# An adaLN block with a gated linear recurrence: the phase sums, the recurrence steps and the sum of squares placed elsewhere in the step order

**Trace summary.** One profiled execution on the slowest core, in us unless ns is written; L12 is line 12 of the kernel. 1 busy time (PEld: TensorE's weight loads), 2 busy tenths in 40 slices (PEclk: granted clock), 3 DMA queues, 4 the chain that ended last, 5 costly groups with the idle time before them and its releaser, 6 DMA issues.

```text
span 2230.6 us, 27136 instructions
## 1 busy us (share of the span) xinstructions
PE 1996.0 (89%) x9186; PEld 1104.0 (49%) x9186; DVE 1548.1 (69%) x2448; ACT 1119.4 (50%) x1754; POOL 407.1 (18%) x393
## 2 busy tenths in 40 slices
PE   5651799999999999999999999999999999999997
PEld 4531345545454545545454545545454545555554
DVE  6869785858667685858677685858677685858632
ACT  5674736445363636445363636445363636454331
POOL 3322111111112111111211111111211111111211
PEclk9565999999999999999999999999999999999998
DMA  6411122323132232323132232323132322323233
GB/s 216 135 56 30 57 46 78 57 57 67 45 85 56 60 62 75 56 56 75 43 79 56 66 56 75 56 59 73 40 88 51 75 48 75 56 56 57 48 57 57
DMA packets 72040, 147.45 MB, mean 66 GB/s; under 512 B 8513, under 2 KB 16705, under 8 KB 72002
## 3 DMA queue, kind: packets, MB, share of 16 engines
q0 software_dynamic: 24832, 75.51, 18.8%
q1 hardware_dynamic: 47170, 71.46, 9.3%
HBM read 54.67 MB, written 33.55 MB: 40 GB/s over the span
## 4 chain that ended last, share of the span: by engine, by line
PE 68%; DVE 8%; ACT 7%; issue 5%; DMA 4%; POOL 0%; ACTq 0%; POOLq 0%; DVEq 0%
PE PG L448 17%; PE Y L458 16%; PE PU L448 15%; PE PX L313 10%; PE PX L390 7%; DMA hid<-sqr 4%; ACT ev L581 3%; DVE xs L1056 2%; PE PX L471 2%; DVE hb L1081 1%; ACT ra L623 1%; PE PX L364 1%; DVE ra L1048 1%; DVE rd L1045 1%; DVE xri L1035 1%
## 5 line engine op out<-in xcount | busy, mean ns | idle before, releaser
L458 PE MATMUL Y<-wpr,hr 128*128 128x512 f32 x2048 | 566.0, 418 | 0.0
L448 PE MATMUL PG<-h,wgu 128*128 128x512 f16 x2048 | 505.0, 389 | 3.6 <-DVE h L939 2.5
L448 PE MATMUL PU<-h,wgu 128*128 128x512 f16 x2048 | 493.0, 384 | 0.0
L458 PEld LDWEIGHTS Y<-wpr,hr 128*128 128x128 f32 x2048 | 385.1, 189 | 104.6
L689 ACT ACTIVATE hid<-PG 128x512 f32<-128x512 f32 x256 | 152.0, 594 | 503.2 <-PE PG L448 502.3
L696 ACT ACTIVATE hr<-hb 128x512 fp32r<-128x512 f32 x256 | 161.2, 630 | 390.8 <-DVE hb L1081 390.4
L1081 DVE SCALAR_TENSOR_TENSOR hb<-PU,hid 128x512 f32<-128x512 f32 x256 | 176.2, 688 | 254.1 <-PE PU L448 254.0
L448 PEld LDWEIGHTS PU<-h,wgu 128*128 128x128 bf16 x2048 | 203.5, 99 | 245.6 <-issue 18.7
L448 PEld LDWEIGHTS PG<-h,wgu 128*128 128x128 bf16 x2048 | 184.1, 100 | 260.7 <-issue 68.9
L313 PE MATMUL PX<-wout,xs 128*128 128x512 f16 x768 | 206.4, 435 | 83.6 <-DVE xs L1056 83.6
L1227 POOL TENSOR_TENSOR tick<-tick 128x1 f32<-128x1 f32 x112 | 53.5, 478 | 935.8 <-ACT sqr L701 935.8
(11 more groups left out here) (164 smaller groups left out, 2415.3 us busy)
## 6 DMA issues: line engine op xcount, KB each, us to landing
hid<-sqr POOLq DMA_DIRECT2D x112, 512.0 KB, 4.5
z<-in_L_attn_x_dram SPq DMA_DIRECT2D x32, 512.0 KB, 4.0
x1n<-in_L_attn_x_dram SPq DMA_DIRECT2D x32, 512.0 KB, 4.1
out_dram<-x1n SPq DMA_DIRECT2D x32, 512.0 KB, 2.8
sqr<-in_L_ffn_w_gate_up_dram SPq DMA_DIRECT2D x32, 256.0 KB, 3.7
out_dram<-yb POOLq DMA_DIRECT2D x16, 512.0 KB, 5.7
out_dram<-ev POOLq DMA_DIRECT2D x16, 512.0 KB, 7.5
sqr<-in_L_ffn_w_proj_dram SPq DMA_DIRECT2D x16, 256.0 KB, 3.1
```

The lines of the kernel that those rows point to most:

```text
L448: last = mm(bank[:, :], wgu[:, k, up * H + hm * P:up * H + (hm + 1) * P], h2[:, p, k, :], start=k == p == 0, stop=k == KD - 1 and p == 1)
L458: last = mm(Y[j][:, :], hr[:, hm % 4, p, j * P:(j + 1) * P], wpr[:, hm, :], start=hm == p == 0, stop=hm == HM - 1 and p == 1)
```

**Timings so far.**

| quantity | before |
|---|---|
| time, median of 3 (lowest to highest) | 2232.04 us (2227.62 to 2237.14) |
| time of the profiled execution | 2232.28 us |
| its span | 2230.6 us |
| TensorE matmuls busy | 1996.0 us (89%) |
| VectorE busy | 1548.1 us (69%) |
| ScalarE busy | 1119.4 us (50%) |
| GpSimd busy | 407.1 us (18%) |
| mean granted TensorE clock | 0.934 of full speed |
| chain that ended last | PE 68%, DVE 8%, ACT 7%, issue 5%, DMA 4% |

**Reference program.**

```python
h = _layernorm(x, axis=-1) * (1 + ca) + sa
x = x + ga * rglru_forward(h, ...)
h = _layernorm(x, axis=-1) * (1 + cb) + sb
x = x + gb * ffn(h, w_gate_up, w_proj)

def rglru_forward(x, ...):
    x_h = jnp.einsum('bsd,dh->bsh', x, W_in) + b_in
    gate_x = jax.nn.sigmoid(block_diag_linear(x_h, Wg_x, bg_x))
    gate_a = jax.nn.sigmoid(block_diag_linear(x_h, Wg_a, bg_a))
    log_a = -8.0 * gate_a * jax.nn.softplus(a_real_param)
    log_a_imag = a_imag_param * gate_a
    a_re, a_im = exp(log_a) * cos(log_a_imag), exp(log_a) * sin(log_a_imag)
    # xr, xi: the halves of x_h, each times gate_x and sqrt(1 - exp(2 * log_a))
    # complex linear recurrence h[t] = a[t] * h[t-1] + x[t] along the sequence
    hr, hi = associative_scan(...)
    return jnp.einsum('bsh,hd->bsd', concatenate([hr, hi]), W_out) + b_out

def ffn(x, w_gate_up, w_proj):          # hidden width 2048, ternary weights
    gate, up = jnp.split(jnp.einsum('bsd,hd->bsh', x, ternary(w_gate_up)), 2, axis=-1)
    h = silu(gate) * up
    return jnp.einsum('bsh,dh->bsd', h * rsqrt(mean(h * h) + eps), ternary(w_proj))
```

**Patch.** Five things are placed elsewhere. The phase sums (`sum_phase`), which stood at the end of step 15, stand in step 14, one half before `hidden_lo` and the other with the rounding (`round_phase`) after it; the difference goes to `rg` instead of `rb` and no longer waits for `q_ready`. The steps of the recurrence stand one step earlier from `root_gain` on, and the split of the state in steps 9 and 10 instead of 11. ScalarE's part of it (`denominator`, `magnitude`, `split_state`) moves along. The matmuls of `ssq` stand in step 1 between the gate and the up product instead of at the end of step 0. ScalarE writes the squares of steps 0 and 1 to `sqr` like the others; an eighth DMA per iteration carries that pair, as a plain copy into `ssum`.

```diff
--- before.py
+++ after.py
@@ -161,7 +161,7 @@
             "ln1_root", "ln2_root", "rms_root")}
 
 
-        SUMS = 16 * (HM // 2 - 1)
+        SUMS = 16 * (HM // 2)
         LN, RMS = NT + 11, 5
         Z2 = 16 * B // NT
 
@@ -488,6 +488,8 @@
                         t2(1)
                     if f:
                         gate_up(hm, 0)
+                    if prev and hm == 1:
+                        ssq()
                     if a1 and hm == 12:
                         t1(0)
                         t1(1)
@@ -520,8 +522,6 @@
                         proj(c, hm - 2, not prev)
                     if hm < 2 and prev:
                         proj(c - 1, HM - 2 + hm, False)
-                    if prev and hm == 0:
-                        ssq()
             iterations(pe, iteration)
 
 
@@ -694,12 +694,9 @@
                     if hm >= 4 or prev:
                         act.wait_ge(sg["proj_done"], n - 3)
                     A(hr[:, hm % 4, 0, :], hb[:, hm % 2, :], ACT.Copy).then_inc(sg["hid_hi"], 1)
-                    if hm == 0 and prev:
-                        act.wait_ge(sg["ssq_done"], c)
-                    if hm >= 6 and hm % 2 == 0:
-                        act.wait_ge(sg["sum_done"], SUMS * c + 16 * (hm // 2 - 2))
-                    A(sqr[:, hm % 4, :] if hm > 1 else ssum[:, hm, :], hb[:, hm % 2, :], ACT.Square)\
-                        .then_inc(sg["hid_sq"], 1)
+                    if hm % 2 == 0 and (hm >= 4 or prev):
+                        act.wait_ge(sg["sum_done"], SUMS * c + 16 * (hm // 2 - 1))
+                    A(sqr[:, hm % 4, :], hb[:, hm % 2, :], ACT.Square).then_inc(sg["hid_sq"], 1)
 
                 for hm in range(HM):
                     if i_is(i, -2):
@@ -731,7 +728,6 @@
                             e5_hi(k)
                     if a2 and hm == 0:
                         root()
-                    if a2 and hm == 1:
                         denominator()
                     if a2 and hm == 2:
                         sines()
@@ -739,9 +735,9 @@
                         hidden(hm)
                     if a2 and hm == 3:
                         cosines()
-                    if a2 and hm == 5:
+                    if a2 and hm == 4:
                         magnitude()
-                    if a2 and hm == 10:
+                    if a2 and hm == 9:
                         split_state(0)
                         split_state(1)
                     if a1 and hm == 13:
@@ -945,28 +941,27 @@
                 phase = ph[:, :, 1:SEQ + 1]
                 xr, xi = xri[:, 0:NG, :], xri[:, NG:2 * NG, :]
 
-                def sum_phase():
-
-
-                    dve.wait_ge(sg["g_free"], KD * (b + 1))
-                    for g in range(NG):
-                        V.tensor_scalar(rf[:, g, :], rb[:, g, :], 1.0, turn[:, g:g + 1], ALU.add, ALU.mult)\
-                         .then_inc(sg["turns_ready"], 1)
-                    dve.wait_ge(sg["turns_ready"], NG * (b + 1))
-                    for n, (g, bb) in enumerate(seg):
-                        V.tensor_tensor_scan(phase[:, n, :], rf[:, g, cols(bb)], rf[:, g, cols(bb)], 0.0,
+                def sum_phase(g):
+
+
+                    dve.wait_ge(sg["g_free"], KD * b + 2 * g + 2)
+                    V.tensor_scalar(rf[:, g, :], rb[:, g, :], 1.0, turn[:, g:g + 1], ALU.add, ALU.mult)\
+                     .then_inc(sg["turns_ready"], 1)
+                    dve.wait_ge(sg["turns_ready"], NG * b + g + 1)
+                    for bb in range(B):
+                        V.tensor_tensor_scan(phase[:, g * B + bb, :], rf[:, g, cols(bb)], rf[:, g, cols(bb)], 0.0,
                                              ALU.add, ALU.bypass).then_inc(sg["phase_summed"], 1)
+
+                def round_phase():
                     dve.wait_ge(sg["phase_summed"], len(seg) * (b + 1))
                     V.tensor_scalar(phase, phase, ROUND, None, ALU.add).then_inc(sg["phase_rounded"], 1)
                     dve.wait_ge(sg["phase_rounded"], b + 1)
-                    dve.wait_ge(sg["q_ready"], NG * (b + 1))
-                    V.tensor_tensor(by_seg(rb[:, :, :]), phase, ph[:, :, 0:SEQ], ALU.subtract)\
-                     .then_inc(sg["turns_off"], 1)
+                    V.tensor_tensor(by_seg(rg), phase, ph[:, :, 0:SEQ], ALU.subtract).then_inc(sg["turns_off"], 1)
 
                 def wrap_phase():
                     dve.wait_ge(sg["turns_off"], a + 1)
                     for g, bb in seg:
-                        V.tensor_tensor_scan(ph[:, g * B + bb, 1:SEQ + 1], rf[:, g, cols(bb)], rb[:, g, cols(bb)], 0.0,
+                        V.tensor_tensor_scan(ph[:, g * B + bb, 1:SEQ + 1], rf[:, g, cols(bb)], rg[:, g, cols(bb)], 0.0,
                                              ALU.add, ALU.subtract).then_inc(sg["phase_wrapped"], 1)
                     dve.wait_ge(sg["phase_wrapped"], len(seg) * (a + 1))
                     V.tensor_scalar(by_seg(rf), phase, HALF_TURN, -HALF_TURN, ALU.min, ALU.max)\
@@ -1135,6 +1130,8 @@
                         norm_apply(1, x1n, "z2_ready")
                     if f:
                         hidden(hm)
+                    if a1 and hm == 14:
+                        sum_phase(0)
                     if a1 and hm == 12:
                         split1(2)
                         split1(3)
@@ -1143,38 +1140,38 @@
                     if a2:
                         if hm == 0:
                             wrap_phase()
+                        if hm == 0:
+                            root_gain()
                         if hm == 1:
-                            root_gain()
+                            invert(0)
                         if hm == 2:
-                            invert(0)
                             invert(1)
+                            invert(2)
                         if hm == 3:
-                            invert(2)
                             invert(3)
+                            gain()
                         if hm == 4:
-                            gain()
-                        if hm == 5:
                             input_i()
                             rotate_in(0)
-                        if hm == 6:
+                        if hm == 5:
                             add_in(0)
                             rotate_in(1)
-                        if hm == 7:
+                        if hm == 6:
                             scan(0)
                             add_in(1)
+                        if hm == 7:
+                            scan(1)
                         if hm == 8:
-                            scan(1)
-                        if hm == 9:
                             rotate_out(0)
                             rotate_out(1)
+                        if hm == 9:
+                            add_out()
+                            split_state(0)
                         if hm == 10:
-                            add_out()
+                            split_state(1)
                     if a1 and hm == 10:
                         dve.wait_ge(sg["x_in"], 16 * B * (b + 1))
                         norm_stats(0, z, b, "ln1")
-                    if a2 and hm == 11:
-                        split_state(0)
-                        split_state(1)
                     if a1 and hm == 11:
                         norm_rstd(0, b, "ln1")
                         norm_polish(0, b, "ln1")
@@ -1191,8 +1188,9 @@
                     if a1 and hm == 13:
                         splitx(2)
                         splitx(3)
-                    if a1 and hm == 15:
-                        sum_phase()
+                    if a1 and hm == 14:
+                        sum_phase(1)
+                        round_phase()
             iterations(dve, iteration)
 
 
@@ -1220,12 +1218,18 @@
 
                 def add_squares(hm):
                     pool.wait_ge(sg["hid_sq"], HM * c + hm + 1)
-                    if hm > 3:
-                        pool.wait_ge(sg["sum_done"], SUMS * c + 16 * (hm // 2 - 1))
-                    if hm > 3 or prev:
-                        pool.wait_ge(sg["ticked"], (HM // 2 - 1) * c + hm // 2 - 1)
+                    if hm > 1:
+                        pool.wait_ge(sg["sum_done"], SUMS * c + 16 * (hm // 2))
+                    elif prev:
+                        pool.wait_ge(sg["ssq_done"], c)
+                    if hm > 1 or prev:
+                        pool.wait_ge(sg["ticked"], HM // 2 * c + hm // 2)
                     G.tensor_tensor(tick[:, :], tick[:, :], tick[:, :], ALU.add).then_inc(sg["ticked"], 1)
-                    G.dma_start(ssum, sqr[:, hm % 4 - 1:hm % 4 + 1, :], accum_op=ALU.add).then_inc(sg["sum_done"], 16)
+                    pair = sqr[:, hm % 4 - 1:hm % 4 + 1, :]
+                    if hm > 1:
+                        G.dma_start(ssum, pair, accum_op=ALU.add).then_inc(sg["sum_done"], 16)
+                    else:
+                        G.dma_start(ssum, pair).then_inc(sg["sum_done"], 16)
 
                 def residual(j):
```

(2 more changed lines are left out.)

**Predicted.** TensorE was taken to bound the kernel; 6.5 + 1.1 + 0.8 - 1.0 = 7.4 us an iteration over about 14 to 15 iterations gave 107 us, so 2232 - 107 = 2125 us, range 2092 to 2165.

**Effect.** New time over old: 0.9391, so faster.

| quantity | before | after |
|---|---|---|
| time, median of 4 | 2230.63 us (2227.62 to 2237.14) | 2095.55 us (2094.02 to 2097.22) |
| span of the profiled execution | 2230.6 us | 2094.7 us |
| TensorE matmuls busy | 1996.0 us | 1936.3 us |
| VectorE busy | 1548.1 us | 1555.8 us |
| mean granted TensorE clock | 0.934 | 0.959 |

After against before the ratio is 0.9391, 95% interval 0.9368 to 0.9414: 135.1 us less. The work is the same, apart from one more DMA per iteration, and yet TensorE is busy for 59.7 us less; the other 76.2 us of the 135.9 us by which the span is shorter are time in which no matmul ran (2230.6 - 1996.0 = 234.6 us before, 2094.7 - 1936.3 = 158.4 us after).

A forecast was written before the change was run, and what follows sets the result against it.

The forecast's parts named there:

- TensorE bounds the kernel: Steady iterations, about 125 us each: TensorE idle only a few microseconds, its longest wait ahead of the product with W_out.
- the wait for the split: Ahead of the product with W_out: TensorE's 4.5 us wait until VectorE split the state should go entirely.
- the wrong norm: VectorE's recurrence: the split was said to come ahead of the second norm's statistics by a whole step.
- a gate product in front: Ahead of ssq: a gate product of 1.74 us covers the 1.1 us wait for the last DMA of squares.
- The clock behind W_out: First 24 matmuls after the long wait: clock loss taken as 2.0 us on the mean, to go entirely.
- The clock behind ssq: Gate and up product after ssq: together 1.7 us slower, about half expected back, 0.8 us.
- because the small matmuls of ssq stay: At ssq: the reason given for winning back only about half of the clock loss behind it, 0.8 us.
- The charge of 1.0 us: 0.5 us for VectorE delays around step 15's hidden, 0.5 us for ScalarE waiting in step 4 for the eighth DMA.
- The rival named in the forecast: Added DMA queues, ScalarE stalls in step 4, crowded VectorE delays up products: 9.3 us cost, 2245 us; slower by over 0.5%: 0.03.

The follow-up runs named there:

- the mean square alone: Kernel before with only squares of steps 0 and 1 to sqr, an eighth DMA, and ssq in step 1 behind the gate product: 2196.33 us, ratio 0.9847.

**Why the prediction came true, and what it mis-sized.**

The time fell by 135.1 us, from 2230.63 to 2095.55 us. The forecast had the way and the mechanism right and the size too small: it stood at 2125 us, 29.5 us above the measured time, which lies only 3.6 us inside the fast end of the range (2092 to 2165 us). The main cause is that TensorE no longer stands ahead of its product with W_out until VectorE has split the state. That wait was up to 4.5 us in 15 iterations (65.8 us in all), and behind it the matmuls ran at a lower clock. With the recurrence and the split alone moved earlier the kernel took 2124.55 us, 105.8 us less than before; with only the split put back into its old step, everything else as after, it took 2170.67 us, 75.1 us more than after. The second cause is the place of ssq, the small product that sums the squares: with ssq alone put back it took 2133.91 us, 38.4 us more than after. The phase sums are the third and small: put back alone they gave 2106.73 us, 11.2 us more. These prices overlap and aren't to be added.

The forecast was 2125 us, 107 us less than before, from 7.4 us in each of some 14.5 iterations; measured were 9.7 us in each. Step by step:

- That TensorE bounds the kernel and its waits are what can be won: held. In an iteration after, it is busy 114.69 of 115.08 us.
- That the wait for the split goes entirely, 4.5 us: held. No wait stands there after. The forecast's reason was the split's place alone; with the split alone put back only 3.2 us returned. The other 1.3 us came from VectorE being late at step 11, which the earlier recurrence mended (`add_out` left step 10). The forecast also names the wrong norm: the statistics that the split now stands ahead of, 2.46 us of VectorE in step 10, are the first norm's (ln1); the second's stand in step 13, behind the split in both kernels.
- That a gate product in front covers the 1.1 us of ssq's wait: held in 13 of the 16 times; 3.9 us of 21.1 are left.
- The clock behind W_out, taken as 2.0 us: too small. From the start of W_out's first 24 matmuls to that of its second 24 it was 9.44 us on the mean of 14 iterations before and 7.05 us after, so 2.4 us. It was set from two iterations, one of which was among the mildest.
- The clock behind ssq, of which half (0.8 us) was to come back: mis-sized, and this is one of the two large terms. In the iteration that was read it was 1.7 us (2.70 and 2.46 us for two products of 1.74), on the mean of 14 iterations 1.5 us (5.0 us for the two instead of 3.48), and nearly all of it came back, with 0.26 us for a shorter ssq. The step that failed is "because the small matmuls of ssq stay". They stayed, and without idle time in front of them they cost no clock: in 13 such iterations of the kernel after the up product behind them took 1.74 or 1.75 us each time. With ssq put back at the end of step 0 the wait was there again in each iteration and the two products were slow in 7 of 14. So the small matmuls alone don't lower the clock, and idle time ahead of them can. It doesn't always: twice in the middle of the kernel after, the last DMA landed late and TensorE stood about 0.5 us ahead of ssq, once with a fall of the clock and once without:

```profile
1426.89 1.94 PE L471 MATMUL PX<-ones,hid 128*128 128x1 f32 x16 [0.48 <-DMA hid<-sqr]
1428.69 3.34 PE L448 MATMUL PU<-h,wgu 128*128 128x512 f16 x8
...
1889.64 1.95 PE L471 MATMUL PX<-ones,hid 128*128 128x1 f32 x16 [0.52 <-DMA hid<-sqr]
1891.45 1.89 PE L448 MATMUL PU<-h,wgu 128*128 128x512 f16 x8
```

```profile
1079.00:1086.00 7.00, 7.00 (x41) 4.76 (x41) 5.60 (x10) 5.05 (x8) 0.50 (x1) 1.00 0.14 26
1426.00:1433.00 7.00, 6.52 (x30) 4.06 (x29) 3.39 (x7) 2.89 (x5) 0.08 (x1) 0.76 0.03 5
1889.00:1896.00 7.00, 6.48 (x38) 4.48 (x38) 4.64 (x9) 3.63 (x6) 1.03 (x1) 1.00 0.00 1
```

  The first rows are ssq (L471) and the up product behind it (L448) in the two iterations. The second rows are stretches: length, busy times of the five engines with their instructions, then the granted clock. It is 1.00 in an iteration without idle time ahead of ssq, 0.76 behind 0.48 us of it, where the up product took 3.34 us, and 1.00 behind 0.52 us of it, where it took no longer than elsewhere.
- The charge of 1.0 us, half for VectorE in steps 14 and 15 and half for ScalarE in step 4 at the eighth DMA: the other large term, and nothing of it came. VectorE was done with the phase work 0.5 us before hidden of step 15 could start, and ScalarE shows no wait for a DMA at all.

Sum of what was mis-sized, an iteration: 0.4 us at W_out, 1.0 us at ssq (1.5 + 0.26 instead of 0.8), 1.0 us of charges, together 2.4 us. 7.4 + 2.4 is 9.8 us, against the measured 9.7. Over the kernel, 59.7 of the 135.9 us of span came from matmuls that took less time, which a list of waits alone doesn't show.

The rival named in the forecast, that the added DMA and the crowded steps of VectorE would make it slower, didn't show. A weak form of crowding is real: with the phase sums left late and the wait ahead of ssq gone, TensorE comes to the first projection of a chunk before VectorE has made room for it and loses 0.5 to 1.2 us there. That is one reason why the mean square alone gave 34.0 us, less than the 38.4 us that ssq's place costs when it alone is taken back out of the full change.

The Trainium skill, TensorE: Matmul & The Clock Gate, Part 1, has the array at one of two levels, 1.2 or 2.4 GHz, with matmuls of 512 columns starting 426.7 ns or 215.7 ns apart. The trace agrees: in the 5 us behind the wait for the split, in the kernel before, the weight loads of successive matmuls start at 1079.34, 1079.77 and 1080.20 us, 0.43 us apart, and at full speed 24 matmuls take 5.20 us, 0.217 us each.

**What to carry to other kernels.**

Where one engine is nearly always busy, price each of its waits with what the matmuls behind it lose: compare the same group of instructions right behind the wait and in a place without one, in all iterations and not in two. When an engine waits for a result that another engine makes in order, look at what stands ahead of that result in the other's list; here the two instructions of the split, moved by two steps and by one, cost 75.1 us when put back, more than half of the gain. And when a wait of the busiest engine goes, it comes sooner to everything behind that wait: look for results that the other engines had ready only thanks to it. Here that is what the phase sums moved earlier paid for.

**What the runs showed of the hardware.**

The cost of a wait in clock isn't fixed. In one kernel, with the split put back, the same wait of 3.22 us ahead of W_out was followed by 24 matmuls in 5.35 us at a granted clock of 1.00 (2.4 GHz) in one iteration and in 8.20 us at 0.59 (mostly 1.2 GHz) in another. With the recurrence alone moved, a wait of 1.14 us ahead of ssq cost nothing in one iteration (clock 1.00), and one of 1.13 us left a clock of 0.63 over the next 9.2 us in another. Before, the wait ahead of W_out was followed by slow matmuls in all 15 iterations, and the one ahead of ssq in 13 of the first 14. What decides it in an iteration was not tried and stays open; no run here varied the length or the moment of a wait by itself.
